# First weights between input loads, VectorE statistics in its waits, and a later start of GpSimd's low halves

**Profiler page.** The page is one execution under the profiler, slowest core; times in us unless marked ns, Lnnn a source line. Parts: engine busy times, 40 slices in busy tenths (PEclk is TensorE's granted clock), DMA queues, the critical chain, the costliest instruction groups (busy, mean ns, idle before and its releaser), DMA issues.

```text
span 184.2 us, 4537 instructions; the slowest of 8 cores (184.2 to 185.4 us)
## 1 busy us (share of the span) xinstructions
PE 173.6 (94%) x1697; PEld 105.6 (57%) x1697; DVE 145.4 (79%) x302; ACT 108.2 (59%) x261; POOL 113.2 (61%) x129
## 2 busy tenths in 40 slices
PE   7989898999999999999999999999999999999793
PEld 2547642554545434445555555765546878798582
DVE  6699889869796975779788898639999969971663
ACT  2157677788988779867584823342315565455340
POOL 6498310299999999951543629987479855471100
PEclk9999999999999999999999999999999999999999
DMA  5669999999200000000000000221000130000001
GB/s 154 188 211 319 243 369 309 314 322 220 26 0 4 2 0 4 0 4 0 0 4 0 5 0 0 50 47 22 18 0 4 32 56 17 0 0 4 0 0 57
DMA packets 13684, 13.83 MB, mean 75 GB/s; under 512 B 5632, under 2 KB 12000, under 8 KB 13408
## 3 DMA queue, kind: packets, MB, share of 16 engines
q1 hardware_dynamic: 12960, 13.03, 24.9%
q10 hardware_dynamic: 704, 0.52, 1.1%
HBM read 12.24 MB, written 0.26 MB: 68 GB/s over the span
## 4 chain that ended last, share of the span: by engine, by line
PE 42%; POOL 26%; DVE 20%; issue 6%; DMA 4%; ACT 1%; POOLq 0%; SPq 0%; DVEq 0%
PE psum L832 9%; POOL work L1992 7%; POOL t L1990 7%; POOL t L1994 5%; PE psum L948 5%; DMA area<-x_in 4%; PE psum L799 3%; PE psum L767 3%; PE psum L917 3%; PE psum L935 3%; PE psum L754 2%; PE psum L886 2%; DVE mneg L1648 2%; POOL area L1999 2%; DVE stats L349 2%
## 5 line engine op out<-in xcount | busy, mean ns | idle before, releaser
L1325 ACT ACTIVATE area<-psum 128x320 f32<-128x320 f32 (+1 forms) x96 | 42.2, 496 | 9.9 <-PE psum L754 8.5
L1648 DVE TENSOR_REDUCE mneg<-psum 128x1 f16<-128x1024 f32 x31 | 37.1, 1221 | 9.5 <-PE psum L708 9.4
L754 PE MATMUL psum<-area 128*128 128x320 f16 (+1 forms) x96 | 27.7, 330 | 0.7 <-ACT area L1325 0.4
L767 PE MATMUL psum<-area 128*32 128x160 f32 (+1 forms) x512 | 22.3, 292 | 0.1
L708 PE MATMUL psum<-area 128*128 128x512 f16 x62 | 18.5, 381 | 0.2 <-DVE mneg L1572 0.2
L1990 POOL TENSOR_SCALAR t<-area,thr 128x1408 f16<-128x1408 f32 (+2 forms) x4 | 12.1, 3032 | 9.7 <-DVE thr L1583 9.6
L754 PEld LDWEIGHTS psum<-area 128*128 128x128 f16 x96 | 9.0, 97 | 15.6 <-ACT area L1325 8.2
L767 PEld LDWEIGHTS psum<-area 128*32 128x32 f32 x512 | 12.7, 109 | 9.2 <-issue 5.9
L2007 POOL TENSOR_TENSOR area<-area 128x512 f32<-128x512 f32 (+1 forms) x11 | 13.9, 1268 | 5.4 <-DVE area L1705 4.2
L948 PE MATMUL psum<-wo_s,area 128*128 128x256 f32 x64 | 15.2, 382 | 0.0
L948 PEld LDWEIGHTS psum<-wo_s,area 128*128 128x128 f32 x64 | 11.7, 190 | 1.8 <-issue 0.2
(11 more groups left out here) (159 smaller groups left out, 417.1 us busy)
## 6 DMA issues: line engine op xcount, KB each, us to landing
wq_s<-wq SPq DMA_DIRECT2D x1, 2048.0 KB, 12.1
area<-f1w SPq DMA_DIRECT2D x2, 1024.0 KB, 17.1
wo_s<-wo SPq DMA_DIRECT2D x1, 2048.0 KB, 21.1
area<-w SPq DMA_DIRECT2D x2, 704.0 KB, 4.9
area<-x_in SPq DMA_DIRECT2D x4, 256.0 KB, 6.8
area<-vals SPq DMA_DIRECT2D x32, 32.0 KB, 1.9
area<-w SPq DMA_DIRECT2D x1, 640.0 KB, 7.3
wk_s<-wk SPq DMA_DIRECT2D x1, 512.0 KB, 9.8
```

What stands on the lines that cost most here:

```text
L754: MM(bank(score_bank(step, part))[:, 0:heads * group_size(step)], KT[:, j, kt * P:(kt + 1) * P], q, start=True, stop=True).then_inc(st_rea ...
L767: last = MM(psum[QD * h:QD * h + QD, 7, 0:n], V0[:, kt, GJ[r][1], :], prob0[:, step % PR, h * n:(h + 1) * n], start=(kt == 0), stop=(kt == ...
L1325: act.activation(prob0[:, step % PR, part * n:(part + 1) * n], bank(score_bank(step, part))[:, 0:n], ACT.Exp, scale=float(D0) ** -0.5).the ...
L1648: dve.tensor_reduce(mneg[:, which:which + 1], psum[:, b:b + 2, :], AX.XY, ALU.max, negate=True).then_inc(max_done, 1)
```

**Starting point.**

| what | before |
|---|---|
| median of the runs | 187.29 us |
| the profiled execution: its time, its span | 187.68 us, 185.4 us on the slowest core |
| busy: TensorE (PE), VectorE (DVE), ScalarE (ACT), GpSimd (POOL) | 94%, 79%, 59%, 61% |
| granted TensorE clock, mean of each core | 1.0 on all eight |
| chain that ended last, share of the span by engine | PE 42%, POOL 26%, DVE 20%, waiting for nothing shown 6%, DMA 4% |

**Reference program.**

```python
x = x + _L0_attn_ref(_layernorm(x), Wq, Wk, Wv, Wo)     # 16 query heads, 4 key heads of 16, rotary, full softmax
x = x + _L0_ffn_ref(_layernorm(x), w1, w2, w3)          # ternary weights: round(w / mean|w|) cut to -1..1
x = x + _L1_attn_ref(_layernorm(x), wq, wk, wv, wo)     # 32 heads of 64, window of 32 behind
x = x + _L1_ffn_ref(_layernorm(x), w1, b1, w2, b2)      # ternary weights, gelu

def _layernorm(x, axis=-1, eps=1e-05):
    m = jnp.mean(x, axis=axis, keepdims=True)
    v = jnp.var(x, axis=axis, keepdims=True)
    return (x - m) / jnp.sqrt(v + eps)
```

**Patch.**

`wqkv0` leaves ScalarE's queue and becomes the third load of SyncE's, behind two of the four pairs of input tiles. Six zero multiplications ahead of the first `turn_keys` become two. VectorE's list changes from statistics 0 and 1, tiles 0 and 1 normalised, statistics 2 to 5, rope 0, tiles 2 to 4 normalised, rope 1, tile 5 normalised, to an alternation of normalising and statistics that has tiles 2 and 3 done ahead of rope 0. GpSimd waits for tile 5 to be normalised before its first `qk_low`.

```diff
@@ SyncE @@
             for i in range(4):
                 loads(xk_loaded[i], (xk[:, 2 * i:2 * i + 2, :],
                                      x_in[2 * i * P:2 * (i + 1) * P, :].rearrange("(t p) d -> p t d", p=P)))
+                if i == 1:
+                    loads(wqkv0_loaded, (wqkv0_s[:], wqkv0.rearrange("(k p) f -> p k f", p=P)))
@@ TensorE @@
-            keep_warm(6, 7)
+            keep_warm(2, 7)
             turn_keys(0)
             keep_warm(2, 7)
             turn_keys(1)
@@ ScalarE @@
             e.dma_start(id32[:], ident).then_inc(ident_loaded, 16)
-            e.dma_start(wqkv0_s[:], wqkv0.rearrange("(k p) f -> p k f", p=P)).then_inc(wqkv0_loaded, 16)
@@ VectorE @@
             for n in range(2):
                 ln_norm(e, 0, n)
-            for n in range(2, 6):
-                key_stats(n)
+                key_stats(n + 2)
+            ln_norm(e, 0, 2)
+            key_stats(4)
+            ln_norm(e, 0, 3)
+            key_stats(5)
             rope0(0)
-            for n in range(2, 5):
-                ln_norm(e, 0, n)
+            ln_norm(e, 0, 4)
             rope0(1)
             ln_norm(e, 0, 5)
@@ GpSimd @@
+            e.wait_ge(xn_ready, 6)
             qk_low(0)
             qk_low(1)
             ln_pow(e, 0, 6, 2)
```

**Effect.** The kernel needs nearly the same time, 0.38% less.

| | before | changed |
|---|---|---|
| median | 187.47 us | 186.86 us |
| ratio, 95% interval | | 0.9962 (0.995 to 0.9974) |
| slowest core's span in the profiled execution | 185.4 us | 185.0 us |
| mean span of the eight cores in it | 185.00 us | 184.38 us |

The ratio is worth 0.71 us (0.0038 x 187.47); it leaves out the three executions of 204 to 208 us, in which cores of one die ran at a lower clock. The profiled execution of the changed kernel took 186.83 us. Its page, on core 0: busy times, and the chain that ended last as shares of the span.

The account below looks back on a forecast made before the run. The prediction took the first 25 us to lie on the chain that set the end, with GpSimd then TensorE nearly full afterwards; about 0.9 us at the ternary weights, less some absorbed, made 0.8 us: 186.5 us, range 185.6 to 187.6.

Parts of the forecast that it names:

- The sum: Whole kernel: about 0.9 us gained at the ternary weights, less some absorbed in the attention, 0.8 us in all.
- Rope 0, forecast 0.9 us earlier: VectorE's rope 0: about 0.9 us earlier, from four fewer zero multiplications ahead of the first turn.
- if the tile and the weights are there: Condition on the about 0.9 us from four fewer zero multiplications: tile and weights must have arrived by then.
- Rope 1 earlier by 1.6 us: VectorE's rope 1: 0.9 us plus two of three normalisations at 0.35 us each, now ahead of rope 0.
- The second pair lands earlier: Second pair of input tiles: earlier with the weights behind it, after a 0.83 us wait; statistics fit into reciprocal-root waits.
- GpSimd's wait for tile 5 spares VectorE's rope addition: GpSimd's first low half: no earlier than about 13 us; VectorE's addition no longer beside it, 0.34 us against 0.78.
- Something absorbed in the attention: After the ternary weights: some of the about 0.9 us gained there is lost, leaving 0.8 us.
- The strongest way to the other side: Pair still near 8.4 us: tile 2's statistics delay the first qkv0 about a microsecond, GpSimd's wait adds: 188.0 us.

**Why the prediction was right, and which of its terms were not.**

**Main cause.** The change shortens the stretch up to GpSimd's first ternary piece, and from there to the end nothing changed (148.6 to 148.7 us in the mean of the cores), so what is gained before that piece reaches the end. Two parts of the change bring about half each. First, VectorE normalises tiles 2 and 3 ahead of rope 0 (rope n is its rotation of tile n): from the first product with the first weights to the ternary piece it is 26.99 us in the mean of the cores instead of 27.54. Second, TensorE has four zero multiplications fewer ahead of that first product: with them put back into the changed kernel it took 186.80 us against 186.25, and with the loads and the zero multiplications changed alone the kernel took 186.91 us against 187.49, the first product at 8.29 us instead of 8.78. The first half needs the weights' new place: with the weights left on ScalarE's queue and the six zero multiplications kept, the new list took 187.70 us, with the weights moved 186.80. GpSimd's wait is no part of the gain: without it the kernel took 186.36 us. Measured a second time, the whole change brought 1.17 us (187.42 to 186.25), of which 0.62 are left with the zero multiplications put back. In the first measurement, 0.71 us, the profiled execution shows most of the second half lost: three cores waited 0.83 to 1.06 us for the weights, and the first product came at 8.74 us. That the other executions of that measurement lost it the same way isn't shown.

**The sum: close, 0.8 us forecast and 0.71 measured (0.9962), but in part by luck, since its parts were other than forecast.** Forecast were 0.9 us by the front (loads and zero multiplications) and 0.7 more by VectorE's new list at rope 1; of both, 0.9 was counted at the ternary weights. In the first profiled execution the front brought 0.04 us there and the list 0.55. Rope 0, forecast 0.9 us earlier, began at 10.82 us in the mean instead of 10.80, and in the second measurement at 10.43. TensorE was indeed done with the zero multiplications 0.96 us earlier in the mean (6.90 against 7.86 us; the last of them ran at 0.21 us each, twice the pace of the first, not more). But two other bounds stood close behind. In the profiled executions of both kernels and of the one with the front changed alone, the first product began on every core, within 0.01 us, at the latest of three times: 0.92 us behind the end of the zero multiplications, 0.96 us behind the start of tile 1's normalising (7.07 us at the earliest), 0.13 us behind the landing of the weights. Before, the zero multiplications were the latest on all eight cores. Changed, they were so on two cores in the first measurement's profiled execution and on one in the second's; the weights were on four in each, tile 1 on the others. So 0.04 us of the 0.96 was seen in the first and 0.39 in the second. The prediction had the condition "if the tile and the weights are there", but gave no time for the weights.

**Rope 1 earlier by 1.6 us: mis-sized.** It came 0.64 us earlier (12.68 to 12.04 us in the mean): 0.04 by the front, 0.60 by the list, where 0.70 was expected of the list. Of that 0.60 us, 0.45 is left at rope 2 (6.33 us behind the first product instead of 6.78), which on the slowest core waits 0.66 us for ScalarE, and 0.55 at the ternary piece.

**The second pair lands earlier: right.** Before, tile 2's statistics began at 7.81 to 8.87 us, with waits for the transfer; changed, at 6.52 to 7.28 us and with 0.09 us of waiting at most. They fit into the wait for the second reciprocal root, as forecast: tile 1 was normalised at 7.28 us in the mean, against 7.23. The pair itself landed at 7.79 to 8.85 us before and at 4.91 to 6.81 us changed. The Trainium skill says in "DMA: Bandwidth & Descriptors", section "Queues, rings and completion order", that a DMA engine takes turns between the queues it has work for and works through one queue in ring order. The trace agrees in so far: with the 384 KB of the weights on the other queue the pair landed 2.1 us later in the mean (8.48 us against 6.33) than with them behind it on the same queue.

**GpSimd's wait for tile 5 spares VectorE's rope addition: wrong.** GpSimd's first low half began at 13.42 us instead of 12.79 in the mean, where "no earlier" was forecast. Without the wait the kernel took 186.36 us (0.993), within the interval of the changed one's second measurement (0.9925 to 0.9952). Rope 1's addition took 0.33 us without the wait too: on the slowest core it began 0.11 us ahead of the low half. In the kernel before, the addition began behind the low half and took 0.78. Without the wait it is the normalising of tile 5 that is held up: 1.25 us instead of 0.41, beside GpSimd's 1.24 us. The Trainium skill's "SBUF — State Buffer", section "SBUF: two separate sides", calls the port pair of the two engines an exclusive lock held for the whole instruction; the trace agrees in so far as the normalising began 0.14 us behind GpSimd's half and ended 0.15 us behind its end.

**Something absorbed in the attention: wrong.** From the ternary piece to the end it was 148.6 to 148.7 us in the mean of the cores in all eight profiled executions.

**The strongest way to the other side, a late second pair that holds up tile 1: right as a mechanism.** It did not come in the changed kernel, since the pair landed early. With VectorE's list and GpSimd's wait but the weights left on ScalarE's queue and six zero multiplications, VectorE waited up to 2.29 us for the second pair, the first product came at 9.76 us, and the kernel took 187.70 us (1.0031, interval 1.0002 to 1.006). Without the new list the new place seems to bring little: with the fewer zero multiplications it was worth 0.58 us (187.49 to 186.91), and these cost 0.55 us when they were put back into the changed kernel.

**Left open.** Why the weights landed up to 7.5 us after their issue in the first measurement's profiled execution and at most 6.6 us after it in the second's, and how the landing scatters in the executions that weren't profiled, stays open. Moving the weights alone, without the fewer zero multiplications and the new list, wasn't tried.

**What to carry to other kernels.**

When a filler ahead of the first real work is cut, write down the time of the next bound behind it, operand by operand and on every core, and take the smallest distance as the gain: here TensorE was free 0.96 us earlier and the weights and tile 1 left 0.04 to 0.5 of it. An engine that works through a fixed list waits with all of it: work for a later tile placed ahead of an earlier one is only as good as the arrival of the later tile's data (187.70 us with the late pair, 186.80 with the early one), so move the load together with the list. With a program on several cores, split each core's span at two or three landmarks: a stretch that agrees between the cores (27.51 to 27.65 us before, 26.91 to 27.17 changed) shows a difference of 0.5 us that one core's chain hides.

**What the runs showed of the hardware that was not expected.**

**The first multiplications' rate changes at another moment on each core.** In the kernel before the twenty zero multiplications took 6.07 us (core 7) to 7.08 us (core 5), and the first product followed 0.92 us behind their end on every core. On core 2 their weight loads first stand 0.43 us apart, then seven take 1.44 us:

```profile
5.37 0.15 PEld L632 LDWEIGHTS psum<-warm 128*128 128x128 f16 x1 [0.28 <-issue]
5.80 0.15 PEld L632 LDWEIGHTS psum<-warm 128*128 128x128 f16 x1 [0.28 <-issue]
6.22 1.44 PEld L632 LDWEIGHTS psum<-warm 128*128 128x128 f16 x7 [0.28 <-issue]
```

512 columns in 0.43 us are the lower of the two levels, 1.2 GHz, and the seven, 0.21 us each, the higher, 2.4 GHz. Yet the granted clock of that core reads 1.00 already from 1 to 4 us, with seven multiplications in the 3 us (us from:to, length, busy of TensorE, its weight loads, VectorE, ScalarE and GpSimd, clock, DMA share, GB/s):

```profile
1.00:4.00 3.00, 2.87 (x7) 1.01 (x8) 2.20 (x2) 1.28 (x1) 2.72 (x6) 1.00 0.60 166
```

So in this opening the spacing tells the rate, and the recorded clock does not.

**Behind an idle time of 2.2 us the clock fell, which cost 1.7 us more.** In the kernel with the new list, but the weights on ScalarE's queue and six zero multiplications, core 4's TensorE waited 2.15 us for tile 1, until 9.72 us. Within about 1 us after it had begun again the granted clock fell to 0.50, which is 1.2 GHz, for about three microseconds:

```profile
8.00:9.00 1.00, 0.00 (x0) 0.00 (x0) 0.27 (x1) 0.00 (x0) 0.00 (x0) 1.00 0.68 227
9.00:10.00 1.00, 0.28 (x2) 0.27 (x3) 0.96 (x4) 0.00 (x0) 0.46 (x2) 1.00 0.20 68
10.00:11.00 1.00, 1.00 (x5) 0.61 (x3) 0.75 (x4) 0.37 (x1) 0.92 (x3) 0.82 0.00 0
11.00:12.00 1.00, 1.00 (x3) 0.63 (x2) 0.97 (x4) 0.00 (x0) 0.70 (x3) 0.50 0.00 0
12.00:13.00 1.00, 1.00 (x3) 0.40 (x3) 0.24 (x2) 0.41 (x2) 0.92 (x3) 0.50 0.11 14
13.00:14.00 1.00, 1.00 (x3) 0.67 (x2) 0.86 (x4) 0.00 (x0) 0.31 (x1) 0.50 0.86 203
14.00:16.00 2.00, 1.09 (x6) 0.50 (x4) 1.25 (x6) 1.31 (x6) 0.00 (x0) 0.99 1.04 266
```

From the first product to the ternary piece that core took 28.60 us, the six cores without the fall 26.91, so the fall cost 1.7 us. Core 6, which waited 2.32 us, fell too and took 28.60 us; the six cores without it had waited 1.28 us at most. That the idle time is the cause is argued from these eight cores. Four of that kernel's twelve executions had such a core (mean clock 0.991) and took 189.3 to 189.7 us; the other eight took 187.6 to 187.8. One of the four was profiled.
